# A routed feed-forward layer: block results stored whole and gathered per token, with two block sets in batch order

## What was changed

A block's weighted result is stored whole, by SyncE, into a DRAM tensor `results` that is laid out like `dispatched`; `send_back` and the token numbers in the rows are gone. GpSimd instead gathers, for each tile of 128 tokens and each of its two choices, the rows that the token's slot names (`gather`, 64 indirect transfers). The blocks are two separate sets, each ordered by batch: 48 for batches 0 to 4 and 31 for batches 5 to 7, 79 in all, each set with its own padding and its own place in each region. `results` is filled with zeros ahead (19 transfers of 1 MB). VectorE finds the first set's blocks, one block to a partition, ahead of the last tile's residual sum, and TensorE puts them in a row. The sums of batches 0 to 3 are made between blocks 48 and 78. The cut diff:

```diff
-    ROW = D + 2
-    REGION = TOKENS + P
+    ROW = D + 1
+    EARLY = 5
+    OFFSET = EARLY * L + 2 * P
+    REGION = TOKENS + 4 * P
     PAD_BLOCK = E * REGION
-    NOWHERE = K * TOKENS
...
-    BLOCKS = (K * TOKENS + E * (P - 1)) // P
-    EARLY = 5
-    FIRST = (K * EARLY * L - E * (P - 1)) // P
-    FIRST -= FIRST % READ
-    REST = BLOCKS - FIRST
-    GROUPS = (B - 2, B - 1, B)
-    QE = len(GROUPS) * E
-    CLOSING = [(b * T, T) for b in range(B - 1)] + [((B - 1) * T + u, T // 2) for u in range(0, T, T // 2)]
+    FIRST = (K * EARLY * L + E * (P - 1)) // P + 1
+    REST = (K * (B - EARLY) * L + E * (P - 1)) // P
+    BLOCKS = FIRST + REST
+    SIZE = (FIRST, REST)
+    QE = (EARLY * E, (B - EARLY) * E)
+    BEHIND = 10
+    CLOSING = [(b * T, T) for b in range(B - 1)] + [((B - 1) * T, T // 2), (N - 2, 1), (N - 1, 1)]
...
-        returned = nc.dram_tensor("returned", [K * TOKENS, D], F32, kind="Internal").ap()
+        results = nc.dram_tensor("results", [PAD_BLOCK + G * P, D], F32, kind="Internal").ap()
...
-        def returns(t, n):
-            return (n - t - 1) // G + 1 if n > t else 0
-
         def blocks_until(b):
-            return min((K * (b + 1) * L + E * (P - 1)) // P, BLOCKS)
+            first = b < EARLY
+            return (0 if first else FIRST) + (K * (b + 1 - (0 if first else EARLY)) * L + E * (P - 1)) // P
+
+        def batch_of(n):
+            return next(b for b in range(B) if b == B - 1 or n < blocks_until(b))
+
+        def blocks_of(b):
+            return sum(1 for n in range(BLOCKS) if batch_of(n) == b)
 
...
+        ZEROED = 16 * (PAD_BLOCK // (G * P) + 1)
+        ADDED_AT = (48, 58, 68, 78)
...
+            sp.wait_ge(zeros_done, 1)
+            for first in range(0, PAD_BLOCK + G * P, G * P):
+                sp.dma_start(results[first:first + G * P, :].rearrange("(p j) d -> p j d", j=G), y_sb[:, :, :]).then_inc(zeroed, 16)
+
             row_of = {}
+            result_row = {}
+
+            def pad_ends(i):
+                sp.wait_ge(end_row_done, i + 1)
+                for row in read(mybir.EngineType.SP, end_row[0:1, i, 0:E], PAD_BLOCK):
+                    sp.dma_start(dispatched[bass.ds(row, P), :], padding[:, :]).then_inc(pads_done, 16)
 
             def load_block(n):
-                if n == FIRST:
-                    sp.wait_ge(end_row_done, 1)
-                    for row in read(mybir.EngineType.SP, end_row[0:1, 0:E], PAD_BLOCK):
-                        sp.dma_start(dispatched[bass.ds(row, P), :], padding[:, :]).then_inc(pads_done, 16)
-                if n % READ == 0:
+                if n == FIRST - 12:
+                    pad_ends(1)
+                if reads(n):
                     part, at = numbers(row_at, n)
                     sp.wait_ge(table_done[part], 4)
                     row_of.update(enumerate(read(mybir.EngineType.SP, at, PAD_BLOCK), n))
                 if n == 0:
+                    sp.wait_ge(pads_done, 16 * (E + 1))
                     sp.wait_ge(dispatch_first, 16 * K * T * EARLY)
                 if n == FIRST:
-                    sp.wait_ge(pads_done, 16 * (E + 1))
+                    sp.wait_ge(pads_done, 16 * (2 * E + 1))
                     sp.wait_ge(dispatch_rest, 16 * K * (N - T * EARLY))
-                wait(sp, return_done[n % G], 16 * (n // G))
+                wait(sp, y_done, n + 1 - G)
                 sp.dma_start(xt[:, n % G, :], dispatched[bass.ds(row_of[n], P), :]).then_inc(xt_in[n % G], 16)
 
-            for n in range(BLOCKS):
-                load_block(n)
-
-            for u, (g, tiles) in enumerate(CLOSING):
-                b = g // T
-                if b + 1 in GROUPS or b == 0:
-                    if g % T == 0:
-                        for t in range(G):
-                            sp.wait_ge(return_done[t], 16 * returns(t, blocks_until(max(b, GROUPS[0] - 1))))
-                sp.dma_start(back[:, g * K * D:(g + tiles) * K * D].rearrange("p (t f) -> p t f", t=tiles),
-                             back_t[b][:, g % T:g % T + tiles, :]).then_inc(back_in[u], 16)
+            def store_block(n):
+                if reads(n):
+                    part, at = numbers(result_at, n)
+                    sp.wait_ge(table_done[part], 5)
+                    result_row.update(enumerate(read(mybir.EngineType.SP, at, PAD_BLOCK + (G - 1) * P), n))
+                if n == 0:
+                    sp.wait_ge(zeroed, ZEROED)
+                sp.wait_ge(y_done, n + 1)
+                sp.dma_start(results[bass.ds(result_row[n], P), :], y_sb[:, n % G, :]).then_inc(results_in[batch_of(n)], 16)
+
+            pad_ends(0)
+            for n in range(BLOCKS + BEHIND):
+                if n < BLOCKS:
+                    load_block(n)
+                if n >= BEHIND:
+                    store_block(n - BEHIND)
             sp.wait_ge(stored, 16 * len(CLOSING))
...
+            pool.memset(y_sb[:, :, :], 0.0).then_inc(zeros_done, 1)
...
-            def send_back(n):
-                wait(pool, y_done, n + 1)
+            def gather(g):
+                if g % T == 0:
+                    pool.wait_ge(results_in[g // T], 16 * blocks_of(g // T))
+                unit = next(u for u, (first, tiles) in enumerate(CLOSING) if first <= g < first + tiles)
                 apart(pool)
-                pool.indirect_dma_start(
-                    out=returned[:, :], out_offset=bass.IndirectOffsetOnAxis(ap=xt[:, n % G, D:D + 1].bitcast(I32), axis=0),
-                    in_=y_sb[:, n % G, :], in_offset=None,
-                    bounds_check=K * TOKENS - 1, oob_is_err=False).then_inc(return_done[n % G], 16)
+                for k in range(K):
+                    pool.indirect_dma_start(
+                        out=back[:, (g * K + k) * D:(g * K + k + 1) * D], out_offset=None, in_=results[:, :],
+                        in_offset=bass.IndirectOffsetOnAxis(ap=slot[:, g * K + k:g * K + k + 1], axis=0)).then_inc(back_in[unit], 16)
 
             for s in range(N + 16):
                 if s >= 16:
@@ -425,8 +454,8 @@
                 if s < N:
                     outer_product(s)
                     b2_split(s)
-            for n in range(BLOCKS):
-                send_back(n)
+            for g in range(N):
+                gather(g)
...
+            def store(u):
+                g, tiles = CLOSING[u]
                 act.wait_ge(both_added, u + 1)
                 act.dma_start(out_t[g // T][:, g % T:g % T + tiles, :],
                               x_sb[:, g * D:(g + tiles) * D].rearrange("p (t d) -> p t d", t=tiles)).then_inc(stored, 16)
+
+            for k in range(-3, BLOCKS + 3):
+                block_step(block_stages, k)
+                if k in ADDED_AT:
+                    store(ADDED_AT.index(k) - 1) if ADDED_AT.index(k) else None
+            for u in range(len(ADDED_AT) - 1, len(CLOSING)):
+                store(u)
...
+            def blocks_of_groups(i):
+                dve.wait_ge(cnt_read, i + 1)
+                step(dve.tensor_scalar(cnt_i[i][:, :], cnt_i[i][:, :], P.bit_length() - 1, None, ALU.arith_shift_right))
+                step(dve.tensor_copy(taken[i][:, E:E + QE[i]], cnt_i[i][:, :]))
+
+            def ends(i):
+                step(dve.tensor_tensor(n_of[i][:, :], taken[i][:, E:E + QE[i]], taken[i][:, 0:QE[i]], ALU.subtract))
+                step(dve.tensor_tensor_scan(end_of[i][:, :], one_row[:, 0:QE[i]], n_of[i][:, :], 0.0, ALU.mult, ALU.add))
+
+            def jumps(i):
+                step(dve.scalar_tensor_tensor(out=start_row[i][:, 0:QE[i]], in0=taken[i][:, 0:QE[i]], scalar=float(P), in1=region_of[i][:, :],
+                                              op0=ALU.mult, op1=ALU.add))
+                step(dve.tensor_tensor(jump[i][:, :], start_row[i][:, 1:QE[i] + 1], start_row[i][:, 0:QE[i]], ALU.subtract))
+                step(dve.scalar_tensor_tensor(out=jump[i][:, :], in0=n_of[i][:, :], scalar=-float(P), in1=jump[i][:, :],
+                                              op0=ALU.mult, op1=ALU.add))
+
+            def experts_found(i):
+                step(dve.scalar_tensor_tensor(out=steps_past[i][:, :], in0=end_of[i][:, :], scalar=block_no[:, 0:1], in1=expert_step[:, 0:QE[i]],
+                                              op0=ALU.is_le, op1=ALU.mult))
+                dve.tensor_reduce(expert_f[i][:, :], steps_past[i][:, :], AX_X, ALU.add).then_inc(found_done, 1)
+
+            def rows_found(i):
+                step(dve.scalar_tensor_tensor(out=rows_past[i][:, :], in0=end_of[i][:, :], scalar=block_no[:, 0:1], in1=jump[i][:, :],
+                                              op0=ALU.is_le, op1=ALU.mult))
+                step(dve.tensor_reduce(row_sum[i][:, :], rows_past[i][:, :], AX_X, ALU.add))
+                dve.scalar_tensor_tensor(out=row_f[i][:, :], in0=row_sum[i][:, :], scalar=start_row[i][:, 0:1], in1=block_row[:, :],
+                                         op0=ALU.add, op1=ALU.add).then_inc(found_done, 1)
+
+            def table(i):
```

(128 more changed lines are left out.)

106 lines of the change are left out of this document (29 added, 77 removed).

## What the kernel has to compute

```python
x = x + attn(layernorm(x), wq, wk, wv, wo)         # scores * causal, no softmax
xm = layernorm(x).reshape(4096, 128)
probs = softmax(xm @ Wg)                           # 8 experts
topk_p, topk_i = top_k(probs, 2)                   # two experts for each token
for e in range(8):                                 # on the rows of xm that chose e
    h = relu(xs @ W1[e] + b1[e])                   # 128 -> 256
    ye = h @ W2[e] + b2[e]                         # 256 -> 128
out = zeros.at[tok_idx].add(y * p_sorted[:, None]) # both results of a token, weighted
x = x + out.reshape(8, 512, 128)
```

## Where the time went without the edit

| what | value |
|---|---|
| median of three runs | 278.8 us |
| profiled execution: its time / its span in the trace | 279.41 / 277.7 us |
| TensorE matmuls, busy | 228.0 us (82%) |
| VectorE, busy | 202.5 us (73%) |
| GpSimd, busy | 183.2 us (66%) |
| ScalarE, busy | 170.3 us (61%) |
| TensorE busy, 20 to 150 us (attention) / 150 to 167 / 200 to 250 (blocks) | 120.69 of 130 / 9.18 of 17 / 43.29 of 50 us |
| DMA share, 0 to 20 / 20 to 150 / 200 to 250 / 250 to 262 us | 0.91 / 0.07 / 0.41 / 0.99 |
| granted TensorE clock, 20 to 150 / 150 to 167 / 200 to 250 us | 0.99 / 0.50 / 0.90 |

### Its profile

How to read it: one execution, slowest core, us unless ns; L and a number is a source line. 1 busy time by engine, 2 the same in 40 slices (tenths; PEclk the granted TensorE clock), 3 DMA queues, 4 the chain that set the end, 5 groups by cost and what they waited for, 6 DMA issues and landing times.

```text
span 277.7 us, 6426 instructions
## 1 busy us (share of the span) xinstructions
PE 228.0 (82%) x1418; PEld 175.9 (63%) x1418; DVE 202.5 (73%) x598; ACT 170.3 (61%) x675; POOL 183.2 (66%) x175
## 2 busy tenths in 40 slices
PE   6699889999999999998856279988919999999200
PEld 6354546666676667665545169887909999999100
DVE  6879999889999998999984848844502455544862
ACT  3543459888978898878697146655603777766000
POOL 3429962113868878687737777777777777777760
PEclk9999999999999999999995559999975999999955
DMA  6970000000100101011101272133345333339994
GB/s 199 313 219 2 0 1 0 2 0 12 41 30 30 41 30 42 29 38 40 52 29 48 64 177 63 60 100 105 111 120 152 108 108 99 104 96 287 331 255 137
DMA packets 32425, 25.49 MB, mean 92 GB/s; under 512 B 4334, under 2 KB 30192, under 8 KB 32390
## 3 DMA queue, kind: packets, MB, share of 16 engines
q1 hardware_dynamic: 23824, 14.52, 19.3%
q0 software_dynamic: 4320, 8.47, 9.2%
q10 hardware_dynamic: 4246, 2.10, 2.7%
HBM read 13.92 MB, written 11.61 MB: 92 GB/s over the span
## 4 chain that ended last, share of the span: by engine, by line
PE 56%; DVE 17%; DMA 9%; issue 8%; POOL 4%; ACT 3%; SPq 2%; POOLq 1%; ACTq 0%; DVEq 0%
PE ps L971 16%; PE ps L1063 8%; PE ps L1074 7%; PE ps L939 6%; POOL returned L417 4%; DMA returned<-y_sb,xt 3%; DVE back L680 3%; PE ps L980 2%; PE ps L1056 2%; DMA xt<-dispatched 2%; PE ps L991 2%; PE ps L962 2%; DVE back L671 2%; DVE o_sb L693 2%; PE ps L983 1%
## 5 line engine op out<-in xcount | busy, mean ns | idle before, releaser
L389 POOL DMA_INDIRECT dispatched<-rows,slot x64 | 65.9, 1030 | 37.3 <-ACT rows L482 17.0
L417 POOL DMA_INDIRECT returned<-y_sb,xt x71 | 71.9, 1013 | 21.6 <-issue 16.5
L971 PE MATMUL ps<-back,causal 128*128 128x512 f32 x128 | 61.9, 606 | 0.0
L881 DVE TENSOR_SCALAR y_sb<-ps,xt 128x128 f32<-128x128 f32 x71 | 24.9, 350 | 47.4 <-PE ps L1075 46.3
L1063 PE MATMUL ps<-xT,w_of 128*128 128x128 f32 x284 | 50.0, 301 | 1.3 <-ACT hT L564 0.6
L1074 PE MATMUL ps<-w_sb,hT 128*128 x284 | 46.0, 287 | 0.1
L564 ACT ACTIVATE hT<-ps,b_col 128x128 f32<-128x128 f32 x142 | 44.1, 366 | 1.2 <-PE ps L1063 0.7
L373 POOL TENSOR_TENSOR back<-qkv 128x1024 f32<-128x1024 f32 x16 | 31.3, 1958 | 20.3 <-ACT qkv L503 20.1
L556 ACT ACTIVATE xT<-ps 128x128 f32<-128x128 f32 x71 | 19.6, 278 | 38.6 <-PE ps L1056 38.4
L1063 PEld LDWEIGHTS ps<-xT,w_of 128*128 128x128 f32 x284 | 39.9, 203 | 3.5 <-ACT xT L556 1.8
L680 DVE TENSOR_TENSOR back<-ps,qkv 128x1024 f32<-128x1024 f32 x32 | 38.9, 1216 | 2.1 <-PE ps L971 1.9
(11 more groups left out here) (171 smaller groups left out, 421.5 us busy)
## 6 DMA issues: line engine op xcount, KB each, us to landing
xt<-dispatched SPq DMA_DIRECT2D x71, 65.0 KB, 1.8
back<-returned SPq DMA_DIRECT2D x7, 512.0 KB, 6.5
x_sb<-x SPq DMA_DIRECT2D x8, 256.0 KB, 5.1
out<-x_sb ACTq DMA_DIRECT2D x7, 256.0 KB, 3.4
returned<-y_sb,xt POOLq DMA_INDIRECT x71, 2.4
w_sb<-w SPq DMA_DIRECT2D x1, 1024.0 KB, 5.9
w_sb<-w SPq DMA_DIRECT2D x2, 512.0 KB, 7.5
dispatched<-rows,slot POOLq DMA_INDIRECT x64, 2.3
```

Source lines behind the costliest of these rows:

```text
L389: pool.indirect_dma_start(out=dispatched[:, :], out_offset=bass.IndirectOffsetOnAxis(ap=slot[:, g * K + k:g * K + k + 1], axis=0), in_=row ...
L417: pool.indirect_dma_start(out=returned[:, :], out_offset=bass.IndirectOffsetOnAxis(ap=xt[:, n % G, D:D + 1].bitcast(I32), axis=0), in_=y_s ...
L971: mm = pe.matmul(ps_run[g % 2][:, u, :], causal[:, :], outer[:, g % OUTER_RING, 512 * u:512 * (u + 1)], start=True, stop=True)
```

## Measured

Change in run time: +5.9%.

The changed kernel takes 296.3 us (median, 294.33 to 298.93), against 279.1 us for the kernel before in the same comparison. The ratio is 1.059, with a 95% interval of 1.054 to 1.065: about 16.5 us slower. Medians are over all executions, while ratios and their intervals compare fast executions alone, as some executions of the same kernel take over 1.5% longer at a lower granted clock. The profiled execution took 293.64 us, with a span of 291.9 us.

A forecast was written before the change was run, and what follows sets the result against it. GpSimd's returns bounded the kernel before; now the last block ends near 254 us, then store 2.6, gathers 10.4, landing 2.6, sums and output 3.5: 273 us span, 274.5 us device time, range 269 to 282.

The forecast's parts named there:

- about 7 us for the slow start, the waits where the result ring waits for a whole batch's stores, and SyncE: Block phase: about 7 us beyond the blocks' pace for slow start, ring waits and SyncE's two transfers a block.
- 254 us: End of the block phase: the last of 79 blocks, starting at 159 us, ends near 254 us.
- the 88 us for their pace: Block phase on TensorE: 79 blocks, eight more than before, at 1.11 us each are 88 us.
- The 0.50 us an issue: SyncE's queue in the block phase: two transfers a block at about 0.50 us each.
- its way to slower: Block phase: SyncE, near 1.3 us a block, becomes the pace; last result stored near 262 us, time 282 us; slower 0.22.
- its last block at 255 us: Kernel before: TensorE finished its last block at 255 us, while GpSimd's last return starts to land at 268.09 us.
- only the eight of batch 7 must wait for the last block: End of the kernel: of 64 gathers replacing the returns, only batch 7's eight wait for the last block.
- the 19 us of the forecast: After the last block: store lands 2.6, eight gathers issue 10.4, last lands 2.6, sums and output store 3.5 us.
- 3 us was forecast for the table: Before the blocks: first set's table leaves their start, so they start some 3 us earlier, at 159 instead of 162 us.
- Steps that took 4.2 us between places and softmax: Before the last residual sum: about 2.5 us of steps go into a wait of 2.02 us there.
- The zero fill: During attention: 19.9 MB of zeros through DMA engines that were 7% busy should cost little.

## Afterwards

### Why the prediction was wrong

The prediction was 274.5 us, 269 to 282; the kernel took 296.3 us.

**The main cause is SyncE's queue.** The change gives SyncE a load and a store for each of 79 blocks, beside eight padding stores in the middle and the reads of two tables. It issues a block in 1.25 to 1.30 us, where TensorE computes one in 1.11 us, so loads and stores went out late, TensorE waited for loads, and GpSimd's gathers, which set the end, waited for stores. With every second store issued by ScalarE instead, and bytes, blocks and gathers unchanged, the kernel took 284.2 instead of 296.3 us, 1.1% slower than before instead of 5.9%. With an 8 KB transfer put back in SyncE's queue in place of each store that had left, it took 294.6 us: the number of issues costs, not the bytes. Six of the 79 blocks hold no token with these inputs; without them, and with all stores on SyncE, the kernel took 290.5 us, so the extra blocks have a smaller part.

**The step that failed** is the term of the sum "about 7 us for the slow start, the waits where the result ring waits for a whole batch's stores, and SyncE". Counted as the forecast did, from the start of the blocks, the 79 blocks took 109.7 us (first matmul at 159.96 us, last result done at 269.63 us, where 254 us was forecast). Less the 88 us for their pace, the term of 7 us came to about 22 us: 17.2 us lost between the first and the last result, and the rest in the slow start. The 0.50 us an issue was right (0.53 measured). What was not done is the sum for eight blocks: 16 issues at 0.53 us are 8.5 us, two table reads with about 0.55 us each bring it near 9.6 us, already above TensorE's 8.9 us, and the trace has 10.0 to 10.4 us. A queue slower than the engine that it feeds loses more with every block, and eight padding stores (4 us) come on top, with 6.08 us of idle time ahead of block 32. The forecast had this as its way to slower, with 1.3 us a block, and gave it 282 us: the mechanism with too small a price. It counted the pace alone, and left out that late stores also hold up the ring (5.16 us ahead of block 63) and the gathers behind it.

**A misread row may have made the 7 us look enough.** The forecast had TensorE finish its last block at 255 us in the kernel before. That is where the chain that ended last leaves TensorE; VectorE's last result starts at 258.62 us. By the same count as above, the kernel before lost 18.9 us in its 71 blocks (97.7 us from 161.25 to 258.97 us, less 78.8 us), 7.95 us of idle time ahead of block 28 among it, behind the same eight padding stores. It cost nothing there, as GpSimd's returns ended later still. Some of it may be loads that waited for landed returns (43.0 us of SyncE's waits), which the change takes away; how much would be left could not be read off, but the padding stores stay.

**That of the gathers "only the eight of batch 7 must wait for the last block"** was true to the letter and misleading. The second set's first 15 blocks must all be stored before the first of 24 gathers, and these need 30 us on GpSimd while the 16 blocks behind need 18 us. In the changed kernel they began at 252.41 us and the last was issued at 283.48 us. So the tail from the last result took 22.6 us, instead of the 19 us of the forecast, which is also what it took before (19.1 us).

**What was right, and how nearly.** The first result comes 1.7 us earlier, where 3 us was forecast for the table. Steps that took 4.2 us between places and softmax are done ahead, but the last residual sum came at 149.55 instead of 147.86 us. The extra blocks were put at 88 us for 79 blocks, and with half of the stores on ScalarE the last of the 79 results came at 256.04 us, near the 254 us of the forecast; leaving out the six that hold no token brought about 0.8% there. The zero fill cost little: 19.9 MB went through while the attention ran, and the places of batch 5 were found at 143.67 instead of 142.95 us; whether these 0.7 us are the fill's no run shows.

**Why there was nothing to win behind it.** With both repairs, half of the stores on ScalarE and 73 blocks, the kernel took 279.8 us, level with the kernel before (ratio 1.003, 0.9996 to 1.006). GpSimd then issues gathers without a pause from 198 to 269 us. It had been the bound before as well: 71 returns at 1.30 us from 176.29 us on, the last at 268.09 us. With both repairs 64 gathers at 1.25 us begin at 182.85 us, once the first batch's blocks are stored, pause once for 5.58 us, and the last goes out at 268.77 us. What the shorter list saves, the later start and the pause take back.

The Trainium skill, page "DMA: Bandwidth & Descriptors", section "Anatomy of one DMA — SWDGE (gpsimd) path", gives about 50 ns for the sequencer's dispatch of a transfer (on GpSimd's path) and puts most of some 2 us of fixed cost into the completion at the target. In this trace a store from SyncE, issued at 249.99 us, had landed 1.62 us later, which is of that size; how much of it is completion, no run here shows. The dispatch figure does not carry over to SyncE's queue, where the issues are 0.53 us apart.

Open is how much of the last 1.1% each of its parts has: with half of the stores on ScalarE, a run that left out eight of the 64 gathers (282.4 us) could not be told from the one with all of them (284.2 us).

### What to carry to other kernels

Before work is moved to a queue, add up all that the queue has to issue for one step of the pipeline, register reads and occasional extras included, and compare it with the step of the engine that it feeds: anything above it is a loss that grows with every step. Where an engine works through a list behind the main loop, look for the gate that opens its last stretch; the last block may not be it. Time that TensorE loses behind another engine's list costs nothing until that list is taken away, so read the last result from the engine that makes it, and not from where the critical chain leaves it. A range whose slow end is a named mechanism should carry that mechanism's whole price, here both for what waits for loads and for what waits for stores.

### What the runs showed of the hardware that was not expected

In SyncE's queue an 8 KB transfer from 16 partitions takes as much time as one of 64 KB from 128: with a load it makes 1.00 us (187.12 to 188.12 us), and a store with a load 1.05 to 1.09 us. The zero fill moved 426 GB/s for 40 us, with the DMA engines full, and TensorE and VectorE were busy for 37 and 38 of those 40 us (the row has the busy us of PE, PE's weight loads, DVE, ACT and POOL, the granted clock, the DMA share and GB/s):

```profile
20.00:60.00 40.00, 37.27 (x168) 22.40 (x168) 38.47 (x60) 24.97 (x101) 21.52 (x13) 1.00 1.01 426
```
